# A gated layer's keys in front of its queries, scores as products of rounded parts, next rows' transfer behind the norm

### What is the reference?

```python
q = (hidden_states @ Wq.T).reshape(B, L, H, D)
k = (hidden_states @ Wk.T).reshape(B, L, KVH, D)
v = (hidden_states @ Wv.T).reshape(B, L, KVH, D)
q = _apply_rope(q, cos, sin)
k = _apply_rope(k, cos, sin)
...
scores = jnp.einsum('bhnid,bhnjd->bhnij', qc, kc)
decay = jnp.where(causal, jnp.exp(G[..., :, None] - G[..., None, :]), 0.0)
y_intra = jnp.einsum('bhnij,bhnjd->bhnid', scores * decay, xc)
...
y = y / rms * gnorm_w
y = y * (gate * jax.nn.sigmoid(gate))
return y.reshape(B, L, H * D) @ Wo.T
```

### What was edited?

Keys are projected and rotated at the head of the step, ahead of the queries, and VectorE makes their high and low parts. The queries come in two halves, each with its own semaphore, its own rotation, a rounded copy on ScalarE and a low part on GpSimd. The three scores, one float32 product each, become three fp32r products each (high by high, low by high, high by low). ScalarE's transfers of the next decay rows are issued behind the norm's exponential and not ahead of its logarithm; the two query copies stand on either side of that exponential. VectorE finishes the output of the step before behind both rotations, in every group.

```diff
@@ -334,6 +334,17 @@
...
+        with nc.sbuf_tensor("q_low", [P, 1024], F32R) as q_low_t:
+            lql = q_low_t[:, :]
+            with nc.sbuf_tensor("q_high", [P, 1024], F32R) as q_high_t:
+                lqh = q_high_t[:, :]
+            with nc.sbuf_tensor("k_low", [P, 256], F32R) as k_low_t:
+                lkl = k_low_t[:, :]
+            with nc.sbuf_tensor("k_high", [P, P], F32R) as k_high_t:
+                k_high = k_high_t[:, :]
@@ -388,6 +399,7 @@
         lv = take(256)
         lsq, ones_r = lM[:, 0:1024], mrow[:, 0:P]
+        lkh = (mrow[:, P:2 * P], k_high)
         lrope = take(512).rearrange("p (c t) -> p c t", c=2)
 
@@ -864,11 +876,11 @@
             for n in range(3):
                 newton(4, n)
+            E.link(pool.memset(ones, 1.0))
+            pool.tensor_copy(ones_r, ones).then_inc(S["onesr"], 1)
             straight("b2f")
 
             L = 4
-            E.link(pool.memset(ones, 1.0))
-            E.link(pool.tensor_copy(ones_r, ones))
 
             def lows(step):
@@ -884,6 +896,13 @@
                     E.need("fh", c + 1)
                     E.sig(pool.tensor_tensor(fcol(1, c), lrs[:, c * 512:(c + 1) * 512], f32(fcol(0, c)), ALU.subtract), "fl")
+
+            def query_low(step):
+                E.to(L, step)
+                for j in range(2):
+                    E.need("qh", j + 1)
+                    at = slice(j * 512, (j + 1) * 512)
+                    E.sig(pool.tensor_tensor(lql[:, at], lq[:, at], f32(lqh[:, at]), ALU.subtract), "qu")
 
             def group(g):
@@ -918,7 +937,7 @@
                         weights(g - 1, step - 2, "out", 2, *((11,) if g % 2 == 0 else (9,)))
                     if b == 2:
-                        weights(g, step - (3 if g else 2), "pq", 1, 1)
+                        weights(g, step - (3 if g else 2), "pq", 2, 1)
                     if step:
                         lows(step - 1)
@@ -926,9 +945,10 @@
                         weights(g - 1, step - 2, "out", 2, *((13,) if g % 2 == 0 else (11,)))
                     if b == 2:
-                        weights(g, step - (3 if g else 2), "pq", 1, 3)
+                        weights(g, step - (3 if g else 2), "pq", 2, 3)
                     if g == GROUPS - 1 and b > 1:
                         straight("b2a", 2 * b - 3, 2 * b - 2)
+                    query_low(step)
                     if step:
                         rests(step - 1)
@@ -1166,6 +1186,14 @@
                         E.need("pss", c + 1)
                         E.sig(act.activation(lrs[:, c * 512:(c + 1) * 512], PS[:, 3 + c, :], ACT.Ln, scale=1.0 / LD, bias=epscol), "lnb")
+                def query_high(step, j):
+                    E.to(l, step)
+                    E.need("rq", j + 1)
+                    at = slice(j * 512, (j + 1) * 512)
+                    E.sig(act.activation(lqh[:, at], lq[:, at], ACT.Copy), "qh")
+
+                def norm_exp(step):
+                    E.to(l, step)
                     for c in range(TT):
                         E.need("lnb", c + 1)
@@ -1188,6 +1216,8 @@
                         E.sig(act.activation(ldx, lgb[:, 512:1024], ACT.Exp), "dex")
 
+                    def next_rows(b):
+                        E.to(l, g * BATCH + b)
                         E.need("dex", 2)
                         if b < 3:
@@ -1219,6 +1249,11 @@
                         if b or not first_group:
                             norm(g * BATCH + (b - 1))
+                        query_high(g * BATCH + b, 0)
+                        if b or not first_group:
+                            norm_exp(g * BATCH + (b - 1))
+                        query_high(g * BATCH + b, 1)
+                        next_rows(b)
                         if b or not first_group:
                             his(g * BATCH + (b - 1))
@@ -1229,6 +1264,7 @@
                 ln_hi(0, bank=0)
                 norm(GROUPS * BATCH - 1)
+                norm_exp(GROUPS * BATCH - 1)
                 his(GROUPS * BATCH - 1)
 
@@ -1622,10 +1658,10 @@
                     first_group = i is None
 
-                    def rope(dst, src, n):
+                    def rope(dst, src, n, tmp):
 
                         cosv, sinv = lrope[:, 0:1, :], lrope[:, 1:2, :]
-                        dv, tv = (z.rearrange("p (h t) -> p h t", t=SEQ) for z in (dst, ltmp[:, 0:n * SEQ]))
+                        dv, tv = (z.rearrange("p (h t) -> p h t", t=SEQ) for z in (dst, tmp))
                         dve.tensor_tensor(dv, src, cosv.broadcast_to([P, n, SEQ]), ALU.mult)
                         dve.tensor_tensor(tv[0:64], src[64:128], sinv[64:128].broadcast_to([64, n, SEQ]), ALU.mult)
@@ -1639,14 +1675,21 @@
                             dve.tensor_copy(dts, DT[:, :, g * GH:(g + 1) * GH])
                             E.link(dve.tensor_copy(wxs, WX[:, :, g * GH:(g + 1) * GH]))
-                        E.need("pq", 1)
-                        E.sig(rope(lq, PS[:, 0:2, :].rearrange("p a (h t) -> p (a h) t", t=SEQ), GH), "rq")
+                        for j in range(2):
+                            E.need("pq", j + 1)
+                            at = slice(j * 512, (j + 1) * 512)
+                            E.sig(rope(lq[:, at], PS[:, j, :].rearrange("p (h t) -> p h t", t=SEQ), 2, ltmp[:, at]), "rq")
 
                     def keys(b):
                         E.to(l, g * BATCH + b)
                         E.need("pk", 1)
-                        E.need("rq", 1)
-                        E.sig(rope(lk, PS[:, 2:3, 0:SEQ], 1), "rk", 1 if g % 2 == 0 else 2)
+                        E.link(rope(lk, PS[:, 2:3, 0:SEQ], 1, lv))
+                        for t in range(TT):
+                            ins = dve.tensor_copy(lkh[t], lk[:, t * P:(t + 1) * P])
+                        E.link(ins)
+                        for t in range(TT):
+                            ins = dve.tensor_tensor(lkl[:, t * P:(t + 1) * P], lk[:, t * P:(t + 1) * P], f32(lkh[t]), ALU.subtract)
+                        E.sig(ins, "rk", 1 if g % 2 == 0 else 2)
                         if g % 2 == 0:
                             both = PS[:, 5, :].rearrange("p (t a d) -> p a t d", t=TT, a=2)
@@ -1682,13 +1725,10 @@
                     for b in range(BATCH):
                         step = g * BATCH + b
+                        keys(b)
                         queries(b)
-                        if g % 2:
-                            keys(b)
                         if step:
                             finish(step - 1)
-                        if g % 2 == 0:
-                            keys(b)
                         if g == GROUPS - 1 and b == 2:
                             E.to(l, step - 2)
@@ -1713,6 +1753,7 @@
                             weights(g, 8)
 
+                dve.wait_ge(S["onesr"], 1)
                 group(0, None)
                 for g in range(1, GROUPS):
@@ -2105,11 +2146,11 @@
                         weights(b, 4)
                         E.need("mm", 0)
-                        wide(0, wq1[g % 2], b, range(3))
+                        E.sig(wide(0, wq1[g % 2], b, range(2)), "pq")
                         if b or i is not None:
                             norms(g * BATCH + (b - 1))
                         E.to(l, g * BATCH + b)
-                        E.sig(wide(0, wq1[g % 2], b, range(3, GH)), "pq")
+                        E.sig(wide(0, wq1[g % 2], b, range(2, GH)), "pq")
 
                     def keys(b):
@@ -2139,12 +2180,17 @@
                         E.need("rk", 1)
                         E.need("mm", 0)
-                        q4 = lq.rearrange("p (h t) -> p h t", t=SEQ)
+                        E.need("qh", 2)
+                        qh4, ql4 = (q.rearrange("p (h t) -> p h t", t=SEQ) for q in (lqh, lql))
                         for j, (bank, kt, qt) in enumerate(((0, 0, 0), (1, 1, 1), (5, 0, 1))):
+                            dst = PS[:, bank, :].rearrange("p (h i) -> p h i", h=GH)
+                            at = slice(qt * P, (qt + 1) * P)
                             if j == 2:
                                 E.need("rk", 2)
-                            E.sig(pe.matmul(PS[:, bank, :].rearrange("p (h i) -> p h i", h=GH), lk[:, kt * P:(kt + 1) * P],
-                                            q4[:, :, qt * P:(qt + 1) * P], start=True, stop=True), "ps")
+                            pe.matmul(dst, lkh[kt], qh4[:, :, at], start=True, stop=False)
+                            pe.matmul(dst, lkl[:, kt * P:(kt + 1) * P], qh4[:, :, at], start=False, stop=False)
+                            E.need("qu", 2)
+                            E.sig(pe.matmul(dst, lkh[kt], ql4[:, :, at], start=False, stop=True), "ps")
 
                     def values(b):
```

(15 more changed lines are left out.)

### Where does the old version spend its time?

One profiled execution on the slowest core, in us unless ns is written; L12 is line 12 of the kernel. 1 busy time (PEld: TensorE's weight loads), 2 busy tenths in 40 slices (PEclk: granted clock), 3 DMA queues, 4 the chain that ended last, 5 costly groups with the idle time before them and its releaser, 6 DMA issues.

```text
span 2029.9 us, 37737 instructions
## 1 busy us (share of the span) xinstructions
PE 1878.6 (93%) x14840; PEld 1517.7 (75%) x14840; DVE 1329.5 (65%) x2554; ACT 1071.5 (53%) x1912; POOL 805.0 (40%) x1080
## 2 busy tenths in 40 slices
PE   5889996999999999999999999988999979799997
PEld 4767764887888888888888888766777757677765
DVE  6767772556677777777777877655655735767753
ACT  3435552545666656666666666642555544245542
POOL 6799993741333433443343435473000336000001
PEclk8979997989999999999999999998999999889998
DMA  3100000201121211212121212021000111000001
GB/s 110 36 2 3 3 3 15 67 11 35 42 63 52 63 43 52 63 52 63 47 68 53 61 50 58 21 68 47 2 2 2 42 34 42 1 3 3 3 2 42
DMA packets 45679, 72.49 MB, mean 36 GB/s; under 512 B 4768, under 2 KB 14112, under 8 KB 45504
## 3 DMA queue, kind: packets, MB, share of 16 engines
q1 hardware_dynamic: 35248, 52.05, 8.6%
q10 hardware_dynamic: 9776, 17.44, 3.0%
q0 software_dynamic: 480, 0.60, 0.1%
HBM read 67.44 MB, written 2.23 MB: 34 GB/s over the span
## 4 chain that ended last, share of the span: by engine, by line
PE 70%; POOL 14%; DVE 6%; issue 4%; ACT 3%; DMA 2%; ACTq 0%; POOLq 0%; SPq 0%; DVEq 0%
PE PS L1755 47%; POOL dq L838 6%; POOL dq L839 4%; PE PS L2146 3%; PE PS L2017 3%; PE PS L1905 3%; PE PS L1979 2%; PE PS L1961 2%; PE PS L2157 1%; PE PS L2160 1%; PE PS L2158 1%; PE PS L1771 1%; PE PS L1927 1%; PE PS L1999 1%; POOL wC L675 1%
## 5 line engine op out<-in xcount | busy, mean ns | idle before, releaser
L1755 PE MATMUL PS<-wC,xT 128*128 128x256 f32 (+2 forms) x1776 | 296.8, 321 | 10.8 <-DVE xT L1531 4.8
L1055 ACT ACTIVATE fa<-PS 128x384 f32<-128x384 f32 (+1 forms) x384 | 181.5, 526 | 223.6 <-PE PS L1982 222.2
L1755 PEld LDWEIGHTS PS<-wC,xT 128*128 128x128 f32 x1776 | 253.7, 195 | 35.4 <-issue 13.2
L1433 DVE TENSOR_REDUCE small<-PS 128x3 f32<-128x384 f32 (+1 forms) x384 | 213.2, 598 | 68.9 <-PE PS L1961 67.3
L1755 PE MATMUL PS<-wC 128*128 128x512 f32 x768 | 188.6, 401 | 0.7 <-DVE wC L675 0.5
L674 POOL CAST wC<-stage 128x512 fp32r<-128x512 f32 x94 | 63.1, 671 | 300.7 <-PE PS L1755 231.5
L1755 PEld LDWEIGHTS PS<-wC 128*128 128x128 f32 x768 | 143.1, 188 | 47.0 <-issue 15.1
L886 POOL TENSOR_TENSOR wC<-fa,wC 128x512 fp32r<-128x512 f32 x64 | 89.4, 1417 | 191.1 <-ACT wC L1177 191.1
L799 POOL TENSOR_SCALAR small<-small 128x2 f32<-128x2 f32 x34 | 7.6, 224 | 358.8 <-DVE small L1305 318.5
L1755 PE MATMUL PS<-rt,wC 128*128 128x256 f32 x1152 | 147.1, 286 | 2.2 <-ACT fa L1168 2.2
L1755 PE MATMUL PS<-xT,wC 128*128 128x256 f32 x1152 | 149.1, 289 | 0.0
(11 more groups left out here) (279 smaller groups left out, 3991.7 us busy)
## 6 DMA issues: line engine op xcount, KB each, us to landing
fa<-scratch_G ACTq DMA_DIRECT2D x66, 256.0 KB, 4.2
stage<-in_w_l1a_q SPq DMA_DIRECT2D x32, 256.0 KB, 3.5
stage<-in_w_l1a_g SPq DMA_DIRECT2D x32, 256.0 KB, 3.1
stage<-in_w_l1a_o SPq DMA_DIRECT2D x32, 256.0 KB, 3.6
stage<-in_w_l1a_kv SPq DMA_DIRECT2D x17, 256.0 KB, 3.3
stage<-in_w_l2a SPq DMA_DIRECT2D x12, 256.0 KB, 2.8
stage<-in_w_l3a SPq DMA_DIRECT2D x12, 256.0 KB, 2.8
x<-in_x SPq DMA_DIRECT2D x4, 512.0 KB, 10.2
```

The source lines that it names most:

```text
L1055: E.sig(act.activation(V.pt[:, 2 * (i % 2) + j, 0:cols], PS[:, j, 0:cols], ACT.Exp, scale=c["scale"]), "pt")
L1433: E.sig(dve.tensor_reduce(nm[:, o_ % 2, 0:n, h:h + 1].rearrange("p t h -> p (t h)"), PS[:, 2 + j, 0:384 if c["causal"] else 512].rearrange ...
L1755: ins = pe.matmul(dst, a, b_, start=(i == 0 and not begun), stop=(i == len(terms) - 1), skip_group_check=True)
```

### How long did it take before?

| what | value |
|---|---|
| median of 3 runs | 2032.34 us (2028.74 to 2035.46) |
| the profiled execution | 2031.76 us, span 2029.9 us |
| TensorE busy over the span | 1878.6 us (93%) |
| VectorE, ScalarE, GpSimd busy | 1329.5, 1071.5, 805.0 us |
| stretch 470 to 1300 us (gated layer): TensorE busy | 821.26 of 830 us |
| stretch 600 to 800 us: TensorE, VectorE, ScalarE, GpSimd | 198.12, 151.34, 127.89, 77.34 us |
| granted TensorE clock in that stretch | 1.00 |
| TensorE's waits, 470 to 1300: scores for rotated keys; gates for the norm's logarithm | 3.1 us in 3; 2.2 us in 2 |

### What was expected?

The prediction took TensorE to bound the kernel in the gated layer (821.26 of 830 us busy). Its terms, -15 - 3 + 16 + 0 to 8, summed to about +2 us: 2034 us likeliest, between 2016 and 2052.

### Did it help?

Change in run time: +0.26%.

The kernel became slightly slower: a median of 2038.59 us (2032.95 to 2040.89, 9 runs) beside 2032.71 us before (9 runs); the ratio is 1.0026, with a 95% interval of 1.0014 to 1.0038. The profiled execution has a span of 2038.7 us, 8.8 us over the 2029.9 us of before.

A forecast was written before the change was run, and what follows sets the result against it.

The forecast's parts named there:

- Nine fp32r products: In each step's scores, about 2.12 us replace six float32 passes of 2.59 us: 0.47 us saved, 15 us over 32 steps.
- The old waits: TensorE's waits for rotated keys and the norm's logarithm, 5 us in the table, should mostly go: 3 to 5 us.
- The path in front of the scores in odd groups: VectorE's late rotation, then copy and low part, make TensorE wait some 1.5 us in about 11 steps: 16 us lost.
- Even groups escape: Even groups' steps have 3 us more of projections before the scores, so they just avoid the odd groups' wait.
- The other side: Strongest slower way: ScalarE's copies queue behind exponential and transfers; even groups and outputs wait, 0.5 us more a step, 2050 us.

### Why was the prediction right, and where a term was off?

The prediction was no change as the likeliest case, 2034 us, with 2016 to 2052 as range; measured were 2038.59 us against 2032.71, +0.26% (+0.14 to +0.38). The main cause of the outcome: TensorE gains 0.51 us a step by the cheaper score products, and loses more than that in 11 of the 16 steps of odd groups, because VectorE is still splitting weights when the keys are there, and the rotated queries, their rounded copy and their low part keep TensorE waiting for 1.2 to 2.0 us. With those weight splits left out the 16 odd steps took 390.14 us in place of 411.49, the copies' waits were gone, and the kernel took 2015.94 us, 0.9903 of before. The chances (0.33 faster, 0.33 within 0.3%, 0.34 slower) hardly chose between the outcomes, so what can be judged is the steps:

- *Nine fp32r products save 0.47 us a step, 15 us in all.* Right. Steps of even groups without waits went from 27.38 to 26.87 us, 0.51 us, which is 16 us over 32 steps.
- *The old waits, 3 to 5 us, go.* Right in direction, and too small by half or more. The new order with float32 scores and without any parts took 2021.34 us, 0.9952 (0.9934 to 0.9969), about 10 us under before; 8.5 of the 10.5 us that its layer gained by the trace were in odd groups, whose steps went from 24.7 to 26.1 us down to 24.5. The prediction summed only the waits that the profile lists; odd steps with no listed wait also took 24.7 us, 0.2 more than with the new order. What part of the order brings this was not separated. And one old wait did not go: the 2.28 us for rotated keys in the first step grew to 3.56 us with the new order alone.
- *The path in front of the scores in odd groups: rotation done 14.1 us into the step, low part 16.1 to 16.5 us, TensorE there at 14.4; about 11 steps wait 1.5 us, 16 us in all.* The path was right to 0.2 us: 13.93, 16.28 and 14.44 us in the step shown. 11 steps waited for copies, and the waits in steps behind the first sum to 7.9 + 8.0 = 15.9 us. What they cost is more: taking the weight splits away gave back 21.4 us. The step shown took 25.67 us and one without waits 23.99, 1.68 us less, while its listed waits sum to 1.19: the gaps at the two waits are 0.72 and 0.80 us longer than in the step without, where the list counts 0.56 and 0.63, and the products behind start 0.08 and 0.11 us later. In two of the steps the clock fell after the wait: products 0.63 us long, steps of 28.06 and 27.78 us where the like step of another group took 25.67. The splits are not the whole loss: without them the odd steps still take some 6 us more than the 392.04 us of the new order with float32 scores less 0.51 us a step; that rest stands in the second step of each group and in the last two steps of the layer. Its listed waits are 2.0 us for low parts and 1.1 us in front of the last values; the remainder was not looked into.
- *Even groups escape.* Right: 26.87 us in nearly all of them.
- *The first step was not priced.* The prediction's sum has no term for it. It cost 4.4 us: 19.34 against 14.90. Nothing else runs there for TensorE to do, so VectorE's longer list (keys with parts, then two half rotations, one of them held up to 1.49 us at its last operation beside GpSimd's selection) is waited for in full, 5.93 us in place of 2.28, and the granted clock of the 14 us from 486 us on was 0.65 and not 1.00. With the new order and float32 scores the step took 14.92 us, and the clock in that window was 1.00. That the parts cause it is shown by that; how much of it is the clock's was not measured by itself. Of the 4.4 us, 3.6 lie ahead of the first score product (11.91 us behind the start of the gates' products, 8.27 before). The lower clock goes on into the second step, which takes 28.98 us in place of the 26.87 of its like; that loss stands in the sum of the even groups.
- *The other side: ScalarE's copies queue behind the exponential, and even groups and outputs wait too, 2050 us.* It did not come: no such waits stand in the trace. With both copies put ahead of the exponential the copies' waits fell by only 3.3 us, and the kernel took 2079.96 us, since the norm and with it the output of the step before then came late, for 37.1 us of waits. The order that the change has is the better one.

So by the traces: the order -10.5 us, the parts and their products on top of it -5.5 us in even groups, +19.5 us in odd ones and +4.4 us in the first step: +7.9 us over the layer. The sum of the prediction, +2 us, had a gain that was too small and a loss that was too small, and they nearly cancelled: that the time came out so close to the forecast is in part luck, while the path of the odd steps was read rightly.

### What carries over to other kernels?

When a product is made cheaper by splitting its operands, the splitting stands in front of it: add up the whole chain from the engine that begins it, with what that engine still has in its list, and compare it with the moment at which the consumer gets there, for each kind of step. Here half a microsecond won per step was lost again by waits of 1.2 to 2.0 us, and in a few places by a fall of the clock behind them. In a list worked in order, moving one operation ahead delays all behind it: here the second of two copies, put ahead of an exponential that then came some 2.7 us later, made the kernel 41 us slower than with one copy on either side.

### What did the runs show of the hardware?

With the weight splits cut to 8 columns, a split's two operations on VectorE took 0.98 and 1.22 us while GpSimd subtracted in SBUF, in place of 1.24 and 1.67 us with 512 columns; the subtraction of 512 columns takes 0.69 us where GpSimd does nothing. The subtraction of 8 columns ended at 812.92 us, 0.02 us behind GpSimd's (812.90): most of the time is that of GpSimd's operation, not of the columns. The Trainium skill, "SBUF — State Buffer", section "SBUF: two separate sides", says that VectorE and GpSimd share a pair of ports as an exclusive lock, among others for a VectorE operation with two SBUF inputs against a GpSimd one that reads SBUF, and that whichever starts first holds it for the whole instruction; the trace agrees (1.22 us for 8 columns). So fewer columns shortened the split by only 0.7 us of 2.9. Much of the split's time ahead of the keys is thus waiting for GpSimd; a run in which the two do not meet was not made.

After the change, two idles of TensorE of 1.34 and 0.64 us in an otherwise full stretch were followed by products 0.63 us long, starting 0.43 us apart, which is 512 columns at 1.2 GHz (granted clock 0.89 from 640 to 656 us); behind two idles of 0.56 and 0.63 us the products kept their starts 0.23 us apart, near 2.4 GHz. The Trainium skill, "TensorE: Matmul & The Clock Gate", Part 1, section "What's actually happening", gives TensorE's clock two states, half and full; the two spacings here agree.
